# Rotary projections without a second weight matrix: the rotation by shifted-partition multiplies on VectorE, and a projection schedule one unit ahead

## The edit

`wr` is gone: phase A no longer makes it, and a projection is three matmuls into one bank instead of six into two. The columns of `wq` for queries and keys are reordered (element outside, head inside), so that the two halves of all four heads are the two halves of the partitions; VectorE multiplies the bank by cosines, and each half of its partitions by sines into the other half's partitions. ScalarE writes the high part twice and no `top` copies; the DMAs take all 96 rows of a head at once (four DMAs of 192 KB for each half instead of eight of 64 KB). The projection buffers are two rooms used in turn, and a projection waits until the copies of the one two before it have landed. All values are copied by ScalarE, as are the sums; the reciprocals stay in eight pieces on VectorE. Sequences are the outer loop over units, the first two projections of a unit are made in the unit before its predecessor ends, the last unit's diagonal scores move into the unit before it, and the output projection starts one beat earlier. The first expert weights are split two beats later.

```diff
-                    for i, w in enumerate((wq, wr)):
-                        free(("proj", n, p), i)
-                        products(pe, ring_bank(("proj", n, p), i)[:, :],
-                                 [(w[:, 0, cols], rs[:, 0, at]), (w[:, 0, cols], rs[:, 1, at]),
-                                  (w[:, 1, cols], rs[:, 0, at])]).then_inc(turned, 1)
+                    free(("proj", n, p))
+                    products(pe, ring_bank(("proj", n, p))[:, :],
+                             [(wq[:, 0, cols], rs[:, 0, at]), (wq[:, 0, cols], rs[:, 1, at]),
+                              (wq[:, 1, cols], rs[:, 0, at])]).then_inc(turned, 1)
...
             @block.vector
                     if kind == "proj":
-                        if o > 2:
-                            dve.wait_ge(lo_ok, o - 2)
-                            dve.wait_ge(top_ok, (o - 2) * HPG)
-                        for i, dst in enumerate((rc, rn)):
-                            dve.wait_ge(turned, 2 * (o - 1) + i + 1)
-                            dve.tensor_tensor(dst[:, u, :], ring_bank((kind, n, p), i)[:, :],
-                                              cs[:, i, k * QB:(k + 1) * QB], ALU.mult).then_inc(rotated, 1)
-                    elif kind == "value" and what < V_DVE:
-                        dve.wait_ge(v_ps, what + 1)
-                        dve.tensor_copy(vo[:, what, :], acc[what % 2][:, :]).then_inc(v_dve, 1)
+                        sines, _, rows = room_of(n, what)
+                        sent = before(n, what)
+                        if sent:
+                            dve.wait_ge(*sent)
+                        dve.wait_ge(turned, o)
+                        out, at = ring_bank((kind, n, what)), slice(k * QB, (k + 1) * QB)
+                        dve.tensor_tensor(rows, out[:, :], cs[:, 0, at], ALU.mult).then_inc(rotated, 1)
+                        for a in range(2):
+                            here, there = (slice(i * P // 2, (i + 1) * P // 2) for i in (a, 1 - a))
+                            dve.tensor_tensor(sines[there, :], out[here, :], cs[here, 1, at], ALU.mult
+                                              ).then_inc(rotated, 1)
+                    elif kind == "split" and place[kind, n, what] <= LO_DVE:
+                        high, _, rows = room_of(n, what)
+                        dve.wait_ge(hi_ok, 2 * place[kind, n, what])
+                        dve.tensor_tensor(rows.bitcast(F32R), rows, high, ALU.subtract).then_inc(lo_dve, 1)
...
-                    elif kind == "sum" and ends(what):
-                        dve.tensor_copy(sums[:, :], acc[1][:, :]).then_inc(sum_out, 1)
...
             @block.scalar
                     if kind == "split":
-                        act.activation(hi[:, u, :], rc[:, u, :], ACT.Copy).then_inc(hi_ok, 1)
-                    elif kind == "top":
-                        p, h = what
-                        j, k = halves[p]
-                        dst = q3t[0:DK, b, k, h, :] if j == 0 else k3t[0:DK, b, h, k * QB:(k + 1) * QB]
-                        act.activation(dst, rc[h * DK:(h + 1) * DK, p % 2, :], ACT.Copy).then_inc(top_ok, 1)
-                    elif kind == "value" and what >= V_DVE:
+                        high, copy, rows = room_of(n, what)
+                        act.wait_ge(roped, place["proj", n, what])
+                        for dst in (high, copy):
+                            act.activation(dst.bitcast(F32R), rows, ACT.Copy).then_inc(hi_ok, 1)
+                    elif kind == "value":
...
+                        act.activation(sums[:, o % 2, :], acc[1][:, :], ACT.Copy).then_inc(sum_out, 1)
...
             @block.sync
+                            sp.wait_ge(ex, (n - 1) * NH + ST)      # n >= 2
+                        lo_done(sp, n, what)
+                        sp.wait_ge(hi_ok, 2 * place["split", n, what])
                         for h in range(HPG):
-                            dst = q3t[rows, b, k, h, :] if j == 0 else k3t[rows, b, h, k * QB:(k + 1) * QB]
-                            sp.dma_start(dst.bitcast(F32), src[h * DK:(h + 1) * DK, p % 2, :].bitcast(F32)
-                                         ).then_inc(stacked[j][k][b], 16)
+                            dst = q3t[0:KS, u, k, h, :] if j == 0 else k3t[0:KS, u, h, k * QB:(k + 1) * QB]
+                            sp.dma_start(dst.bitcast(F32), src[h:P:HPG, :, :]).then_inc(stacked[what][u], 16)
...
+        def room_of(n, p):
+            room = rot[(place["proj", n, p] - 1) % 2]
+            low = (2, 1)[halves[p][0]]
+            return room[:, 0, :], room[:, 3 - low, :], room[:, low, :]
...
-        every = [(b, g) for g in range(GROUPS) for b in range(BATCH)]
+        every = [(b, g) for b in range(BATCH) for g in range(GROUPS)]
-        BEATS = 4
+        BEATS = 5
-        FIRST_SPLIT = 10
+        FIRST_SPLIT = TILES - 4
...
         def beside(n):
-            for p, (start, split) in enumerate(((0.0, 0.1), (0.12, 0.22), (0.35, 0.45), (0.55, 0.65))):
-                out += [(start, ("proj", n + 1, p)), (split, ("split", n + 1, p))]
-                out += [(split + 0.02 * (h + 1), ("top", n + 1, (p, h))) for h in range(HPG)]
-            out += spread(n + 1, scores_of(1, 0), 0.42, 0.66) + spread(n + 1, scores_of(1, 1), 0.66, 0.88)
+            if n == 0:
+                ends, at = (0.40, 0.64, 0.88), ((0.0, 0.08), (0.06, 0.16), (0.25, 0.35), (0.42, 0.52))
+            else:
+                ends, at = (0.27, 0.58, 0.88), (None, None, (0.16, 0.26), (0.48, 0.58))
+                out += [(0.01, ("send", n + 1, p)) for p in range(2)]
+            if last:                                               # n + 2 == UNITS
+                ends = (0.25, 0.50, 0.74)
+                out += spread(n + 1, scores_of(0, 0), 0.78, 0.94) + [(0.97, ("maxima", n + 1, 0))]
+                out += [(0.80, ("out_load", n, 0))]
+            if not last:
+                for p, (start, split) in enumerate(((0.64, 0.74), (0.78, 0.87))):
+                    out += [(start, ("proj", n + 2, p)), (split, ("split", n + 2, p))]
+            out += spread(n + 1, scores_of(1, 0), *ends[0:2]) + spread(n + 1, scores_of(1, 1), *ends[1:3])
...
         def opening():
-            out, value = [("proj", 0, 0), ("proj", 0, 1)], iter(range(TILES))
-            for p in range(PROJ):
-                out.append(("split", 0, p))
-                out += [("top", 0, (p, h)) for h in range(HPG)]
-                out += [("value", 0, next(value)) for _ in range(V_DVE // PROJ)]
-                if p + 2 < PROJ:
-                    out.append(("proj", 0, p + 2))
+            out = [("proj", 0, 0), ("proj", 0, 1), ("split", 0, 0), ("send", 0, 0)]
+            out += [("value", 0, next(value)) for _ in range(2)]
+            out += [("proj", 0, 2), ("split", 0, 1), ("send", 0, 1), ("proj", 0, 3)]
...
```

More of the change, by code:

```diff
@@ L50, in phase_a @@
 def phase_a(nc, t, keep):
-    ident, rt, rs, wq, wr, w2 = (keep[n] for n in ("ident", "rt", "rs", "wq", "wr", "w2"))
+    ident, rt, rs, wq, w2 = (keep[n] for n in ("ident", "rt", "rs", "wq", "w2"))
     with ExitStack() as ctx:
@@ L70, in phase_a @@
         tw, wt, wc = (room[0:EMBX, DC * W3 + i * D:DC * W3 + (i + 1) * D] for i in range(3))
-        square = [room[:, DC * W3 + 3 * D:DC * W3 + 4 * D], keep["rn"][:, 1, :]]
+        square = [room[:, DC * W3 + 3 * D:DC * W3 + 4 * D], keep["turned_last"]]
         half = [keep["k3t"].rearrange("p b h s -> p (b h s)"), keep["q3t"].rearrange("p b k h s -> p (b k h s)")]
@@ L141, in squares_of, with folded, fold_of @@
             return sum(n < end for n in own)
+        def folded(part, j):
+            at = wq[:, part, j * D:(j + 1) * D]
+            return at if j == 2 else at.rearrange("p (g d h) -> p g d h", d=DK, h=HPG)
+        def fold_of(j):
+            return pw[j][:, :] if j == 2 else pw[j][:, :].rearrange("p (g h d) -> p g d h", d=DK, h=HPG)
         def wait_squares(eng, n):
@@ L215, in _ @@
                 root_of(GT - 1)
[L216 to L224, removed]
+                pool.wait_ge(rstd_ok, GT)
             @block.tensor
@@ L535, in phase_b @@
         e = [pair[:, 0, :, :], pair[:, 1, :, :], keep["e_room"]]
[L536 to L539, removed]
+        pvs = sb("pvs", [P, 2, QB], F32)
+        sums = sb("sums", [P, 2, QB], F32)
+        rot = [keep["turned"], sb("rot", [P, 3, QB], F32)[:, :, :]]
         set_ = sem("set")
@@ L546, in phase_b @@
         hi_ok = sem("hi_ok")
-        top_ok = sem("top_ok")
         lo_ok = sem("lo_ok")
-        stacked = [[[sem(f"stacked{j}{k}{b}") for b in range(BATCH)] for k in range(2)] for j in range(2)]
+        lo_dve = sem("lo_dve")
+        stacked = [[sem(f"stacked{p}{u}") for u in range(2)] for p in range(2 * NQ)]
         v_ps = sem("v_ps")
         v_act = sem("v_act")
-        v_dve = sem("v_dve")
         smax = sem("smax")
@@ L572, in phase_b @@
         rt, w2 = keep["rt"][0:EMBX, :, :], keep["w2"]
-        wh, wl = ([q3t[:, 0, r, c, :] for c in range(DC)] for r in range(2))
```

(131 more changed lines are left out.)

85 lines of the change are left out of this document (39 added, 46 removed).

## The computation

```python
h = (emb[x] @ W + b) * sqrt(512)
n = layernorm(h)
q, k, v = split((n @ W_qkv.T + b_qkv).reshape(B, S, 16, 96), 3)   # 32 each
def rope(x):                          # half = 16
    rot = concat([-x[..., 16:], x[..., :16]], -1)
    return x * cos + rot * sin
q, k = rope(q), rope(k)
attn = softmax(where(causal, q @ k.T / sqrt(32), -10000))
h = h + (attn @ v) @ W_out.T + b_out
h = h + experts(layernorm(h))         # shared expert + 3 of 7, weighted
```

## Baseline

| | |
|---|---|
| time, median of 3 | 1221.48 us (1220.51 to 1223.94) |
| the profiled execution | 1222.47 us, span 1220.4 us |
| busy: TensorE matmul (PE) | 1155.3 us (95%) |
| busy: weight load (PEld) | 817.1 us (67%) |
| busy: VectorE (DVE) | 603.6 us (49%) |
| busy: ScalarE (ACT) | 533.9 us (44%) |
| busy: GpSimd (POOL) | 380.0 us (31%) |
| granted clock of the profiled execution | 0.978 of full speed |
| chain that ended last | PE 51%, VectorE 1%, the rest under 1% |

### Its profile

How to read it: one execution, slowest core, us unless ns; L and a number is a source line. 1 busy time by engine, 2 the same in 40 slices (tenths; PEclk the granted TensorE clock), 3 DMA queues, 4 the chain that set the end, 5 groups by cost and what they waited for, 6 DMA issues and landing times.

```text
span 1220.4 us, 19756 instructions
## 1 busy us (share of the span) xinstructions
PE 1155.3 (95%) x6136; PEld 817.1 (67%) x6136; DVE 603.6 (49%) x1322; ACT 533.9 (44%) x969; POOL 380.0 (31%) x376
## 2 busy tenths in 40 slices
PE   5788999999999999998999999999999999999995
PEld 4554544444445445776788888888888888888883
DVE  4586777787777772554763464222332224222221
ACT  4357676676776765342212353222422224222221
POOL 7222333333333311211077113232232233232221
PEclk9899999999999999998999999999999999999998
DMA  5022121121211211422143668333353233333332
GB/s 166 18 70 53 27 62 35 36 52 40 49 45 27 62 45 44 173 105 78 53 143 84 212 220 276 57 57 67 76 138 66 53 57 66 53 61 62 53 61 27
DMA packets 53260, 95.38 MB, mean 78 GB/s; under 512 B 11080, under 2 KB 11336, under 8 KB 53016
## 3 DMA queue, kind: packets, MB, share of 16 engines
q1 hardware_dynamic: 36696, 60.78, 16.1%
q0 software_dynamic: 14144, 28.99, 13.3%
q10 hardware_dynamic: 2304, 4.20, 1.3%
HBM read 49.62 MB, written 27.37 MB: 63 GB/s over the span
## 4 chain that ended last, share of the span: by engine, by line
PE 51%; DVE 1%; DMA 0%; ACT 0%; issue 0%; POOL 0%; ACTq 0%; POOLq 0%; DVEq 0%
PE e_ps_g L46 16%; PE e_ps_u L46 15%; PE e_ps_y L46 15%; PE e_ps_h L1631 3%; PE e_ps_x L1594 2%; DMA out<-shared,e_pairs 0%; POOL out L1555 0%; DVE e_hs L1736 0%; ACT L1290 0%; DVE r_eqt L1317 0%; DVE r_gts L1319 0%; DVE r_eq L1316 0%; DVE r_gt L1315 0%; DVE r_rank L1320 0%; DVE e_xl L1708 0%
## 5 line engine op out<-in xcount | busy, mean ns | idle before, releaser
L1555 POOL DMA_INDIRECT out<-shared,e_pairs x54 | 86.8, 1608 | 336.9 <-ACT shared L1652 308.4
L46 PE MATMUL e_ps_g<-W,e_xh 128*128 (+1 forms) x560 | 180.9, 404 | 2.3 <-DVE e_xl L1708 2.3
L46 PE MATMUL e_ps_y<-W,e_hh 128*128 (+1 forms) x560 | 178.3, 399 | 1.8 <-DVE e_hl L1744 1.8
L46 PE MATMUL e_ps_u<-W,e_xh 128*128 (+1 forms) x560 | 172.5, 389 | 0.0
L1736 DVE TENSOR_TENSOR e_hs<-e_ps_u,e_sg 128x512 f32<-128x512 f32 x70 | 48.4, 691 | 230.9 <-PE e_ps_u L46 230.7
L938 PEld LDWEIGHTS b_sc_t<-W 97*128 97x128 f32 x384 | 69.0, 190 | 138.1 <-ACT b_e L1056 74.2
L938 PE MATMUL b_sc_t<-W 97*128 97x512 f32 (+3 forms) x384 | 146.6, 408 | 7.9 <-ACT b_e L1056 5.8
L1056 ACT ACTIVATE b_e<-b_sc_t 128x512 f32<-128x512 f32 (+3 forms) x256 | 120.1, 485 | 76.4 <-PE b_sc_t L938 73.6
L1121 DVE CUSTOM_DVE_ANT_0 b_ring<-b_ring,mask_q 128x128 f32<-128x128 f32 (+3 forms) x256 | 118.8, 516 | 34.1 <-PE b_ring L918 33.3
L46 PEld LDWEIGHTS e_ps_u<-W,e_xh 128*128 128x128 f32 x560 | 105.1, 188 | 22.0 <-issue 0.3
L918 PE MATMUL b_ring<-W 96*128 96x512 f32 (+3 forms) x384 | 114.2, 354 | 2.0 <-DVE b_mx L1118 0.9
(11 more groups left out here) (210 smaller groups left out, 1826.4 us busy)
## 6 DMA issues: line engine op xcount, KB each, us to landing
shared<-in_w SPq DMA_DIRECT2D x14, 1024.0 KB, 7.0
W<-W SPq DMA_DIRECT2D x128, 64.0 KB, 2.0
W<-b_lo SPq DMA_DIRECT2D x128, 64.0 KB, 2.0
out<-shared SPq DMA_DIRECT2D x32, 256.0 KB, 3.0
shared<-in_wg SPq DMA_DIRECT2D x7, 1024.0 KB, 8.3
xn<-shared SPq DMA_DIRECT2D x16, 256.0 KB, 2.1
shared<-out ACTq DMA_DIRECT2D x16, 256.0 KB, 3.2
shared<-in_qkv_w SPq DMA_DIRECT2D x12, 256.0 KB, 3.7
```

The costliest lines, as they stand in the source:

```text
L46: last = pe.matmul(out, l, r, start=(i == 0), stop=(i == len(terms) - 1))
L1555: pool.indirect_dma_start(out=t["out"], out_offset=bass.IndirectOffsetOnAxis(ap=pairs[:, a.at, 0:1], axis=0), in_=y[:, a.u, :], in_offset= ...
```

## Timing with the edit

The edit cost 2.4% of the run time.

The change made the kernel slower: 1251.95 us median (1248.80 to 1254.64, 4 runs) against 1221.89 us (4 runs), ratio 1.0244, 95% interval 1.0215 to 1.0273. The profiled execution took 1252.74 us, its span is 1250.9 us, its granted clock 0.957.

The account below looks back on a forecast made before the run. The prediction took TensorE's order of work to bound phase B, with VectorE the next limit; 21 us from seven units, 1 from the opening and some 3 from the tail, about 25 us together, gave 1197 us, range 1184 to 1214.

Parts of the forecast that it names:

- the sum: Whole kernel: seven units with projections at 3 us give 21 us, opening 1, tail some 3; together about 25 us.
- Twelve matmuls fewer save 3 us in each unit: Steady units of phase B: twelve matmuls at 0.28 us removed, 3.4 us, counted as 3 because some is hidden.
- VectorE, at 87% of a unit, isn't yet the limit: Steady units: VectorE gains 1.4 us to some 40 us, 87% of a 46 us unit, close but not the end.
- The steady units end sooner: Phase B: a steady unit of 49 us, bound by TensorE's order of work, falls to about 46 us.
- The opening gains 1 us: Before the first scores at 74.12 us: the third multiply waits for the first's DMAs instead of a buffer; 1 us gained.
- The last unit has room, so moving work spares 3 us: Last unit: VectorE and ScalarE have room; one more beat there and scores moved out spare some 3 us of tail.
- The other side that the prediction named: Units: VectorE and the ring limit, stalls lengthen eight units by 1.4 us each, about 1233 us; chance of slower 0.11.

## Review

### Why the prediction was wrong

The forecast was 25 us faster, 1197 us; the kernel became 30 us slower, 1251.95 us. The step that failed first: the sum put the new order of the steps at nothing in the units and at small gains in the opening and at the end. That order is the main cause, not the new work. Three places of the plan were moved and all work kept: the split of a projection a unit ahead went behind the last exponentials of the unit, the second projection of the opening was split and sent ahead of the third one's multiply, and the last unit kept its diagonal scores and four beats, as before. With that it took 1224.76 us, 27 us less. In the change's order engines that take their steps strictly in turn stop at a step that isn't ready, TensorE idles, and its clock falls to half behind the gap; from the opening to the experts the time at half clock rose from 33 to 86 us. Below that lies a second cause: even without those stalls there is no gain, because what TensorE saves, VectorE spends.

- *Twelve matmuls fewer save 3 us in each unit.* The mechanism was right, the size somewhat too large. Leaving them out of the old kernel, with nothing moved and the rotated half not swapped, made it 16 us faster (1206.35 us), 2.5 us for each of the five units in the middle; the forecast had 21 us in all.
- *VectorE, at 87% of a unit, isn't yet the limit.* This step failed. Its price was right (a shifted multiply on half the partitions takes 688 ns, as long as a whole one), its effect wasn't: with the three places moved, one whole sine multiply in place of the two halves (2.8 us of VectorE less in each unit, the halves not swapped) shortened a unit from 48.8 to 46.6 us. So 2.2 us of the 2.8 are paid, and they cancel the 2.5 us of the matmuls; that kernel took 1204.93 us, about what the old one takes without the matmuls. A share of 87% of a unit, on average, doesn't say whether TensorE waits for VectorE at times: over five units it waited 8.0 us with the two halves and 2.0 us without, for a bank that they hold and for row maxima behind them. Those 6 us are a part of the 10.9 that the five units gained; the rest isn't traced.
- *The steady units end sooner.* They ended later: five of them took 255.7 us instead of 246.9. The split of a projection a unit ahead stood on ScalarE just before the last exponentials of a unit; its input came late over VectorE and GpSimd, and TensorE idled some 1.5 us. The gap itself cost next to nothing: the one unit whose clock kept its level took 48.9 us. The unit with 2.7 us at half clock took 50.5 us, and those with 5.4 to 7.6 us at half clock took 51.9 to 52.4 us. Filling the gap at the end of six units with seven useless matmuls each kept the clock up and made the kernel 13.5 us faster, with 27 us less at half clock; moving the split alone behind the exponentials made it 12 us faster. The Trainium skill, "TensorE: Matmul & The Clock Gate", section "HAM oscillation — how this bites in real kernels", also reckons the cost of time at the lower clock as half of it; the runs agree (13.5 us for 27). The prediction took the matmuls at the clock of the kernel before and never asked what idle time would do to it.
- *The opening gains 1 us.* It lost 5. The forecast saw that the second projection's low part stands behind the third's wait for the copies, and counted it as nothing against the old wait, which was 1.45 us; in the trace VectorE stands 4.99 us there, ScalarE's values stand behind the third's split, TensorE idles 7.86 us, and the following matmuls run at half clock. The Trainium skill, "PSUM — Partial Sum Buffer", section "Engine vs sequencer instructions", calls these engines' queues strict FIFO; the trace agrees, with that ready step behind the 4.99 us.
- *The last unit has room, so moving work spares 3 us.* Scores moved into the unit before it, and a beat moved into the last one. The last two units and the tail behind them took 189.5 us instead of 181.5. Put back with the other two places they took 180.4 us, 9 us less.
- *The other side that the prediction named* (VectorE and the banks are the limit, each unit grows by 1.4 us, 1233 us) had the direction, and the middle units did grow by 1.8 us each. But with the three places moved they were back at 48.8 us, against 49.4 in the old kernel: VectorE ate the gain and did not make the loss alone.

What stays open: how the 27 us would divide if each place were moved alone. Only the split was moved by itself (12 us); the rest was read from marks of one trace, in which the places can act on one another. The opening and the last unit weren't tried alone.

### What to carry to other kernels

When engines run from one fixed plan, look at each step that waits for another engine and ask what is ready behind it; put the step that waits after the exponentials or copies that TensorE needs next. Price a gap of TensorE by the granted clock behind it, not by its length: here 1.5 us of idle time at the end of a unit cost 1.5 to 3.5 us later, where the clock fell. Work taken from TensorE is a gain only if the engine that gets the new work has room where that work falls; here the forecast left VectorE 13% of a unit to spare, and 2.2 us of the 2.8 that it got were paid all the same.

### What the runs showed of the hardware

A gap of some 1.5 us at the end of a unit in which PE is otherwise busy was followed by half the granted clock in five of the six units shown here; behind the gap at 202 us it stayed at 1.00. That the gap was the cause is shown by filling it: 42 matmuls more, in these gaps, kept the clock at 1.00 behind all of them, and the kernel took 13.5 us less. With one sine multiply fewer the gap was 0.98 us, and the clock fell for 3.4 us behind three of the six, at 232, 327 and 376 us.

The length of the gap doesn't decide it alone. In the old kernel two short idle times of TensorE, 0.69 and 0.25 or 0.26 us, stand close together in each of six units (at 153, 202, 252, 301, 351 and 400 us). The clock fell behind them in every second one, at 203, 302 and 401 us, for 3.4 us each, and not in the others:

```profile
201.93 0.50 PE L938 MATMUL b_sc_t<-W 97*128 97x512 f32 x1 [0.69 <-ACT b_e L1056]
...
203.15 1.94 PE L957 MATMUL b_acc_v<-b_e,shared 128*32 128x512 f32 x8 [0.26 <-ACT b_pvs L1086]
...
204.00:206.00 2.00, 2.00 (x10) 0.83 (x3) 1.22 (x5) 1.28 (x4) 1.27 (x1) 0.50 0.16 39
```

PE's busy share hides this: in two windows of 4 us mostly at half clock it read 4.00 of 4.00 us with 24 and 25 matmuls (of mixed sizes), and 4.00 with 32 and 38 in windows at full clock on either side.
